# Regrouping the sixteen sine activations of a scan kernel: three groups in place of five

### Which function is being tuned?

```python
# xn = layernorm(x), x: [1, 16384, 1024]
delta = softplus(xn @ Wd.T + bd)
a_pos = softplus(a_log) + 1e-4                      # [1024, 16]
# for each time step t, 16 states for each of 1024 channels
state = exp(-delta_t * a_pos) * state + delta_t * b_param * xn_t
y_t = state.sum(-1)
attn = y @ Wo.T + bo
real = xn @ cos(theta + theta_noise)                # all [1024, 1024]
imag = xn @ sin(phi + phi_noise)
out = x + attn + sqrt(real**2 + imag**2)
```

### What does the change do?

The sines of blocks 0 to 11 are taken in two groups of six, behind steps 42 and 58, in place of four groups of three behind steps 36, 45, 54 and 63. The last group, blocks 12 to 15 behind step 74, stays. The noise sums of 14 blocks move to other steps; that of block 1 stays, and that of block 0 is not in the table.

```diff
-NOISE_AT = {20: 1, 29: 2, 31: 3, 35: 4, 36: 5, 43: 6, 44: 7, 45: 8,
-            54: 9, 55: 10, 56: 11, 62: 12, 63: 13, 69: 14, 70: 15}
+NOISE_AT = {20: 1, 27: 2, 29: 3, 31: 4, 32: 5, 44: 6, 45: 7, 46: 8,
+            48: 9, 49: 10, 50: 11, 63: 12, 66: 13, 67: 14, 69: 15}
 PAIR_OF = (0, 1, 2, 3, 4, 5, 0, 1, 2, 3, 4, 5, 2, 1, 3, 4)
-SINES_AT = {36: (0, 3), 45: (3, 6), 54: (6, 9), 63: (9, 12), 74: (12, 16)}
+SINES_AT = {42: (0, 6), 58: (6, 12), 74: (12, 16)}
```

### Where does the old version spend its time?

How to read it: one execution, slowest core, us unless ns; L and a number is a source line. 1 busy time by engine, 2 the same in 40 slices (tenths; PEclk the granted TensorE clock), 3 DMA queues, 4 the chain that set the end, 5 groups by cost and what they waited for, 6 DMA issues and landing times.

```text
span 659.4 us, 7719 instructions; the slowest of 8 cores (655.2 to 659.4 us)
## 1 busy us (share of the span) xinstructions
PE 437.6 (66%) x1784; PEld 176.5 (27%) x1784; DVE 621.5 (94%) x357; ACT 517.2 (78%) x586; POOL 367.6 (56%) x326
## 2 busy tenths in 40 slices
PE   1555654543666758766679778697878767886762
PEld 0533210100112213233324323232323223332320
DVE  3798999999999899999999999999999999899994
ACT  2567879898997999896777988787868776996870
POOL 1745978699767777987445644442543443641310
PEclk9858765565758969687889999999999997999968
DMA  7899025653483226298305415363745322136888
GB/s 227 208 211 273 15 76 150 195 154 101 123 195 92 88 83 166 64 197 187 69 28 127 129 48 113 65 112 48 132 76 104 70 49 79 53 72 89 132 199 212
DMA packets 36012, 79.28 MB, mean 120 GB/s; under 512 B 11392, under 2 KB 11648, under 8 KB 35968
## 3 DMA queue, kind: packets, MB, share of 16 engines
q1 hardware_dynamic: 28192, 55.58, 27.7%
q0 software_dynamic: 7488, 23.07, 23.2%
q10 hardware_dynamic: 288, 0.14, 0.2%
HBM read 68.29 MB, written 23.07 MB: 139 GB/s over the span
## 4 chain that ended last, share of the span: by engine, by line
DVE 31%; ACT 24%; issue 23%; PE 16%; DMA 2%; POOL 1%; DVEq 1%; ACTq 0%; SPq 0%; POOLq 0%
DVE grot L554 29%; ACT abar L703 13%; PE F L931 6%; PE yp L972 4%; PE F L900 3%; DMA xh<-xin 2%; ACT sq L738 2%; ACT cos_bf L729 1%; PE F L888 1%; PE F L946 1%; ACT delta L684 1%; ACT sq L743 1%; ACT L729 1%; ACT y_st L724 1%; ACT L703 1%
## 5 line engine op out<-in xcount | busy, mean ns | idle before, releaser
L703 ACT ACTIVATE abar<-delta,nega 128x1024 f32<-128x1024 f32 (+1 forms) x288 | 293.6, 1045 | 57.5 <-DVE grot L554 56.0
L554 DVE TENSOR_TENSOR_SCAN grot<-abar,gcar,vps 128x1024 bf16<-128x1024 f32 (+1 forms) x153 | 293.6, 1993 | 4.6 <-ACT abar L703 3.4
L972 PE MATMUL yp<-grot,dgr 128*128 128x512 bf16 x512 | 184.0, 436 | 165.9 <-DVE grot L554 136.7
L554 DVE TENSOR_TENSOR_SCAN grot<-abar,win,vps 128x1024 bf16<-128x1024 f32 (+1 forms) x122 | 258.3, 2181 | 7.8 <-ACT abar L703 3.6
L972 PEld LDWEIGHTS yp<-grot,dgr 128*128 128x128 bf16 x512 | 43.1, 102 | 281.5 <-issue 263.0
L1158 POOL TENSOR_TENSOR sq<-sq 128x512 f32<-128x512 f32 x32 | 40.9, 1280 | 60.3 <-ACT sq L738 31.1
L1163 POOL TENSOR_TENSOR xh<-xh,sq 128x512 f32<-128x512 f32 x32 | 40.7, 1272 | 59.2 <-ACT sq L745 34.3
L900 PE MATMUL F<-xnbf,wd_bf 128*128 128x512 bf16 x240 | 70.1, 420 | 0.7 <-ACT obuf L773 0.4
L1138 POOL COPY gcar<-grot 128x2 bf16<-128x2 bf16 x80 | 25.6, 320 | 80.3 <-DVE grot L554 79.9
L931 PE MATMUL F<-cos_bf,xnbf 128*128 128x512 bf16 x192 | 56.9, 424 | 10.7 <-ACT sq L738 6.7
L931 PE MATMUL F<-sin_bf,xnbf 128*128 128x512 bf16 x192 | 51.0, 389 | 0.0
(11 more groups left out here) (134 smaller groups left out, 572.3 us busy)
## 6 DMA issues: line engine op xcount, KB each, us to landing
dgr<-dgm POOLq DMA_DIRECT2D x16, 512.0 KB, 7.1
xh<-xin SPq DMA_DIRECT2D x32, 256.0 KB, 4.2
out<-xh SPq DMA_DIRECT2D x32, 256.0 KB, 2.6
out<-obuf POOLq DMA_DIRECT2D x16, 512.0 KB, 6.6
wo_st<-xin SPq DMA_DIRECT2D x8, 512.0 KB, 10.7
y_st<-xin SPq DMA_DIRECT2D x6, 512.0 KB, 6.2
obuf<-xin SPq DMA_DIRECT2D x5, 512.0 KB, 8.0
wd_bf<-wds POOLq DMA_DIRECT2D x8, 256.0 KB, 7.2
```

Source lines behind the costliest of these rows:

```text
L554: e.tensor_tensor_scan(out=grot[:, g + c0:g + c1], data0=abar[:, ab + c0:ab + c1], data1=v, initial=first, op0=ALU.mult, op1=ALU.add).then ...
L703: e.activation(out=abar[:, ab + c0:ab + c1], in_=delta[:, par + c0:par + c1], func=AF.Exp, scale=nega[:, dt * NST + n:dt * NST + n + 1]).t ...
L972: t = e.matmul(yp[:, a:a + 512], dgr[:, (s % 2) * 2048 + n * P:(s % 2) * 2048 + (n + 1) * P], grot[:, g + a:g + a + 512], start=(n == 0), ...
```

### How long did it take before?

| | |
|---|---|
| time, median of 3 runs | 661.36 us (661.31 to 661.86) |
| profiled execution, its own time | 660.89 us |
| its span on the slowest core | 659.4 us |
| VectorE (DVE) busy | 621.5 us (94%) |
| ScalarE (ACT) busy | 517.2 us (78%) |
| TensorE (PE) busy | 437.6 us (66%) |
| GpSimd (POOL) busy | 367.6 us (56%) |
| VectorE scans, L554 | 293.6 + 258.3 us |
| mean granted TensorE clock, this core | 0.848 |

### What was predicted before the run?

VectorE's recurrence scans were taken to bound the kernel at about 85 to 190 us; waits of 3.0 + 1.9 = 4.9 us, against 1.26 us saved, gave +3.6 us: 665.0 us, range 662.4 to 668.5 us.

### Faster or slower?

The kernel needs nearly the same time, 0.48% more.

The changed kernel takes 664.53 us (663.37 to 665.18, 6 runs) beside 661.34 us for the kernel before (660.74 to 662.06, 6 runs): +3.2 us. The ratio is 1.0048, with a 95% interval of 1.0033 to 1.0062. The span of the profiled core is 662.8 us where it was 659.4 us. A few executions of a kernel run slower, with the cores of one die at a lower granted clock; times and ratios here leave them out.

What follows compares the result with a forecast made beforehand.

Steps and rivals of the forecast that it cites:

- the saved table loads: ScalarE: two of five trips to the sine table go, 5.1 us of its work, claimed to be off the path.
- The two waits: VectorE at each group of six: about 2.5 us each, with adjustments 3.0 us at step 42 and 1.9 us at 58.
- the reserve of four arrays: Four buffers: when a group begins, VectorE has the running scan and three more, three of which take 6.80 us.
- 0.8 us to spare: Group of three in the kernel before: next array ready at about 117.2 us, scans last until 117.96 us.
- 1.07 us for the next array: After the group of three in the kernel before: array ready at about 116.10 + 1.07 = 117.2 us.
- Three more sines: In each group of six on ScalarE: one sine costs 1.09 us, so three more add 3.3 us.
- The softplus pair: ScalarE work of steps 40 and 41, just before the six at step 42: by estimate 0.5 us more wait.
- the window sum: On VectorE at step 58: gives 0.6 us back against the wait at the second six.
- The credit of 1.26 us: Wait for the copied product at 163.81 us, four steps behind the old group at step 63, should go.
- The side cost: GpSimd's noise sums, steps 44 to 50, may wait for late angle loads, delaying step 58's window sum: 1 or 2 us.
- The sum: Whole kernel: waits of 4.9 us against the 1.26 us copied-product wait that goes, giving +3.6 us.

### Why was the prediction right, and where it was not?

**The main cause.** The kernel became 3.2 us slower (664.5 us beside 661.3 us) because ScalarE can be only four decay arrays ahead of VectorE, and six sines with their two table loads outlast these four. Behind step 42 the group began at 102.46 us; the scans in hand ended at 110.01 us, 7.55 us later, and the next scan could start at 112.80 us, 10.34 us later: VectorE waited 2.80 us. Behind step 58 a window sum lay among the work in hand, so 8.27 us stood against 9.97 us, and the wait was 1.70 us. With the same groups at the same steps but no table loads (2.83 us less for the first group) both waits were gone and the kernel took 660.5 us; with the noise sums of the change and the old groups of three it took 661.6 us.

**That the saved table loads bring nothing.** The prediction took them for work off the path. Two trips, four loads of 1.28 us, are gone, and ScalarE's busy time fell by 4.2 us (517.2 to 513.0), while the kernel became slower. The Trainium skill, *ScalarE: Activation LUTs*, section *What ACT_TABLE_LOAD costs*, gives a switch to another table 1283 ns for the load and 1380 ns more for a drain. This trace agrees on the load. It doesn't show the drain at that size: from the start of the decay array before the load to the first sine are 2.45 us (101.31 to 103.76), and with Exp in place of Sin, so without a load, 1.04 us (102.02 to 103.06), so the switch cost 1.41 us in all.

**The two waits.** Forecast 3.0 and 1.9 us, measured 2.80 and 1.70 us. The method, the reserve of four arrays against the length of the group, was right; the sizes came near in part by luck, since errors of both signs met. The prediction started from a group of three in the kernel before, which it gave 0.8 us to spare. It counted 1.07 us for the next array, but from the start of an array to the start of the scan that waits for it are 1.38 us (111.42 to 112.80), so by that the spare was 117.96 - 116.10 - 1.38 = 0.48 us. Three more sines were put at 3.3 us: the group, from its first table load to the next array, grew from 116.10 - 110.27 = 5.83 us to 111.42 - 102.46 = 8.96 us, by 3.13 us, and the one behind step 58 by 2.75 us. The softplus pair ahead of step 42 was guessed at 0.5 us; the work in hand was 7.55 us there and 117.96 - 110.27 = 7.69 us at the old group, so it cost 0.14 us. With these sizes the sums are 3.13 - 0.48 + 0.14 = 2.79 us and 2.75 - 0.48 - 0.58 = 1.69 us; the 0.58 us are the window sum (8.27 - 7.69 us of work in hand), which was put at 0.6.

**The credit of 1.26 us** was right: the wait for the product that ScalarE copies for VectorE, four steps behind the old group at step 63, went when that group moved. It is read best in the stretch from the start of scan 32 to the start of scan 80, which was 111.48 us before and is 115.26 us in the changed kernel. With the first group of six kept and the second undone into threes behind steps 54 and 63, the wait for the copy was back at 1.66 us, that at step 58 was gone, and the stretch took 115.24 us. That kernel's time, 665.8 us from four runs, was 1.4 us above what was expected, for a cause that stays open. With the first two groups of three as they were and only the second six, together with its three noise sums, the stretch took 111.94 us and the kernel 661.6 us beside 661.3 us, too little to tell from no change. So the second six about pays for itself, and the loss is the first one's, with GpSimd's share below.

**The side cost took another path.** The prediction feared that GpSimd would wait for the loads of the second six angles and pass it on to the window sum at step 58. On seven of eight cores of the changed kernel's trace no noise sum waited for a load; on one a noise sum waited 0.73 us. On the profiled core the window sum followed scan 58 with no gap (128.18 + 22.46, 150.57). GpSimd did cost 0.84 us, at step 48: its window product (the first pass for a slab's lead-in) now ran until 126.11 us, over the start of VectorE's first scan of the slab, which reads its second input from SBUF. That scan took 3.65 us in place of 2.81 us, and 4.42 us on the core where the noise sum ahead of the product had waited for its load. With the noise sums of the change and the old groups of three it took 3.65 to 3.67 us on all eight cores, so the 3.65 us come from the new steps of the noise sums and not from the sixes; only the late load of the one core came with the sixes. With four noise sums moved one to three steps later, so that one fewer stood ahead of the product, the scan took 2.33 us, the stretch was 1.32 us shorter, and the ratio to the kernel before was 1.0031 (1.0018 to 1.0045) beside 1.0048 (1.0033 to 1.0062). The scan's part is shown; that the cost lay within the range was luck of size, as the reason given was another.

**The sum.** Forecast +3.6 us, measured +3.2 us in the time (2.2 to 4.1 us by the ratio's interval) and +3.8 us in the stretch. The waits together were 0.4 us smaller than forecast, and the longer scan of step 48 came on top (0.84 us), less 0.39 us for a shorter scan of step 64. Behind step 80 VectorE's waits are the same in number and nearly in size in both traces, so nothing was given back later.

### What carries over to other kernels?

Taking a rare function that needs another table in fewer groups paid nothing here, because a group must also fit into the reserve of the engine that is fed: three more scans of 2.25 us plus what is left of the running one, with a window sum in one place, 7.5 to 8.3 us. Against it stand about 2.7 us for the two table loads and the gaps at them, 1.04 us for each cosine (0.95 us for each sine), and 1.4 us from the next array's start to the scan's. That makes 7.2 us for three cosines by this sum; the sixes took 10.34 and 9.97 us. A group of three fits, six do not. What didn't fit was lost at once, while the table loads saved were worth nothing, since ScalarE was not what VectorE waited for. That more buffers would lengthen the reserve follows from the program, but no run here changed their number. Before a group is moved, look too at which copy or sum stands a few steps behind its old and its new place; here the wait for a copied product four steps behind was worth 1.3 to 1.7 us, as much as the wait at the second six.

### What was not expected of the hardware?

A scan with both inputs in SBUF and GpSimd's pass did not run side by side. The scan takes 2.32 us alone; over the traces it grew with the time for which a pass of GpSimd (the window product of 3.61 us, or a noise sum of 2.35 us) lay over its start:

| kernel, scan | GpSimd's pass ended after the scan's start | scan | longer by |
|---|---|---|---|
| before, step 48 | 120.00 + 3.61 - 122.94 = 0.67 us | 2.81 us | 0.49 us |
| before, step 64 | 158.05 + 2.35 - 159.84 = 0.56 us | 2.71 us | 0.39 us |
| noise sums of the change, groups of three, step 48 | 121.52 + 3.60 - 123.62 = 1.50 us | 3.65 us | 1.33 us |
| changed, step 48 | 122.50 + 3.61 - 124.61 = 1.50 us | 3.65 us | 1.33 us |
| six without table loads, step 48 | 120.71 + 3.61 - 122.48 = 1.84 us | 3.99 us | 1.67 us |
| changed, core 1, step 48 | 124.44 + 3.61 - 125.78 = 2.27 us | 4.42 us | 2.10 us |
| four noise sums later, step 48 | none | 2.33 us | 0.01 us |

It is longer by the overlap less about 0.17 us each time, as if it stood still until the pass was over. The other way round, GpSimd's small copy, 0.18 us elsewhere, takes 2.09 to 2.19 us when it starts under such a scan, and ends with it (126.05 + 2.19 = 128.24 us beside 124.61 + 3.65 = 128.26 us). Scans that take their second input from PSUM do not grow: with the whole window product beside them (120.48 us, 3.61 us, in the kernel with four noise sums later) two take 4.58 us, which is 2.25 us for the first and 2.33 us for the last. The Trainium skill, *SBUF — State Buffer*, section *Who interferes with whom*, says that a VectorE instruction with two SBUF inputs and a GpSimd instruction that reads SBUF share a read port, and that whichever starts first keeps it while the other waits in full. The traces agree, for the scan as well, in both directions.
